# A two-layer perceiver step: mask branch turned round, index weights projected earlier, other fill matmuls, third score tile in the step of the sums

## The chip, the core and the metric

The kernel runs on one core of one Trainium2 chip. The metric is the device time of one execution in microseconds (us); the value of a kernel is the median of its runs. The engines that matter here are TensorE (PE in the profile, PEld its weight loads, PEldq and PEq its sequencer), VectorE (DVE), ScalarE (ACT), GpSimd (POOL) and SyncE (SP), which issues most of the transfers.

## The reference, cut to what matters

Two layers act on `x`, 2 batches of 128 rows of 128 numbers, with a context of 2 x 2048 rows. Each sublayer is added to `x`, and each sees a layer norm of it.

```
x = x + L0_xattn(norm(x), ctx)              # attention with the context, in the style of BiDAF
x = x + L0_attn(norm(x))                    # index heads pick the 32 best keys of 128 per row
x = x + L0_ffn(norm(x))                     # router, gelu
x = x + L1_xattn(norm(x), ctx, ctx, mask)   # 16 heads of 8, 128 queries, 2048 keys, mask of int32
x = x + L1_attn(norm(x))                    # rotary attention, 16 heads
x = x + L1_ffn(norm(x))                     # 8 experts, top 2
```

In `L0_attn` the index score of a row is a sum over 4 index heads of `weight * relu(q . k)`; the 32 largest are kept, and a softmax of the ordinary scores runs over them. In `L1_xattn` the scores are `q . k / sqrt(8)`, a masked key counts as minus infinity, and a softmax over 2048 keys weighs the values. In the inputs the mask is all ones.

## The kernel before

**Where things are.** Everything lives in SBUF; PSUM's 8 banks of 512 columns are handed from step to step by name. Each engine has a program of its own, written out by hand in the order in which it runs, and the engines meet in semaphores: `then_inc` on what produces, `wait_ge` on what consumes. An engine executes its list strictly in order, so whatever stands behind a wait waits too.

**The keys of L1_xattn** are projected in eight pieces of 512 columns (`keys(i)`, L1064), spread through the first 50 us. Each piece is split into three bf16 parts: the high part on ACT (`key_hi`, L440), rest and middle part on DVE (`key_rest`, L678), the low part on POOL (`key_lo`, L346). SP writes the parts of each batch to DRAM when all are there (`k_out`), and reads them back stacked by head (`stack(g)`, two heads each, `k_in`); `kst` holds a ring of four of the eight stacks.

**The index stage of L0_attn** (PE L1183 to L1245). PE projects index queries and keys, then the rotary query (`query_key(0)`), the products of the four index heads (`hs_ps`), the last key piece `keys(7)`, the index weights and the values (`iw_ps`), the rotary key (`query_key(1)`). ACT turns the products into relu, DVE weighs them with `iw`, takes the top 32 in four rounds (L804, L807), masks the logits (L812 to L815), and ACT takes the exponential. `values(i)` (L1162) are value projections of L1_xattn that fill PE meanwhile; `awake(n)` (L1049) issues n matmuls on constants whose results nobody reads.

**The branch.** DVE finds out whether any mask element is zero; PE loads that flag into a register (L1280) and takes one of two bodies of `wide_attention` (L1334), with and without mask. In the program the masked body stands first and the unmasked one behind it. The other engines run the same list in both cases.

**The wide attention** is `queries()` (L1282: the last value projections, fills, the layer norm's transposes, the query in three parts), then 16 units u, each a pair of heads of one batch. A unit has 8 score tiles m of 128 x 512 (`score`), which DVE reduces to a row maximum (L905), 4 steps n of 8 transposed scores (`score_t`), each an exponential on ACT over 1024 columns (L579), and 4 steps of weighing values (`weigh_values`), two steps later. The unit's maximum goes DVE L899, POOL L381 to L387, PE (`stack_queries_max`), ACT L558, and its rows of results go ACT L564 (`out_rows`), PE (`sum_rows`).

**The ring.** Score tiles and the maxima of units take turns in three PSUM banks. `ring_order` (L37) fixes the turn: an entry may be written when the entry three places before it has been read, a tile by DVE (`s_red`), a maximum by ACT (`qt`). Fourteen tiles (`S_FILL`) run ahead of step 0; then each step issues two.

## Time and profile before

| | us |
|---|---|
| median of 3 runs | 241.46 (240.93 to 242.4) |
| the profiled execution, its own time | 242.65 |
| its span, first to last instruction | 240.9 |
| PE busy | 205.0 |
| DVE busy | 151.4 |
| ACT busy | 126.4 |
| POOL busy | 43.7 |

The profile is of one execution. Busy time of PE holds matmuls that only fill, and its matmuls overlap, so it is no measure of how near PE is to its limit. The mean granted clock of TensorE over the span is 0.943 of 2.4 GHz; the clock has two levels, 1.2 and 2.4 GHz. In views in order of time the first number is the start in us from the span's start, the second the time taken by the whole row; a row can stand for several instructions (xN), and square brackets hold the idle time of that engine before it, and what ended it.

### The profile page before, as it was taken

How to read it: one execution, taken by the hardware profiler on the slowest of the kernel's cores; microseconds unless marked ns; L12 is line 12 of the kernel's file. 1: busy time of each engine (PE TensorE's matmuls, PEld its weight loads, DVE VectorE, ACT ScalarE, POOL GpSimd, SP SyncE). 2: the span in 40 equal slices, each digit the busy share in tenths (PEclk: the TensorE clock that was granted, in tenths of full speed). 3: DMA queues.
4: the chain of work that ended last, by engine and by line, in shares of the span. 5: the costliest groups of instructions: out<-in, count | busy, mean ns of one | idle time of the engine just before them, and what ended most of it. 6: DMA issues, size and time to landing. Idle time of an engine off the chain costs nothing.

```text
span 240.9 us, 4873 instructions
## 1 busy us (share of the span) xinstructions
PE 205.0 (85%) x1909; PEld 129.3 (54%) x1909; DVE 151.4 (63%) x364; ACT 126.4 (52%) x211; POOL 43.7 (18%) x109
## 2 busy tenths in 40 slices
PE   5979997799940899699999999999999688898875
PEld 4537885598530644345555555555554345465555
DVE  2575637396461028978888888888881237874360
ACT  2155435243170123467888888888889501483150
POOL 4001506230103000111111111111111014930100
PEclk9999999889996599959999999999999979999997
DMA  6999991076874000002532425100000000000000
GB/s 193 338 304 371 415 393 72 3 259 121 152 147 127 4 3 1 0 3 44 90 71 64 86 48 117 22 0 3 3 1 3 3 0 0 0 0 3 0 0 22
DMA packets 6480, 20.97 MB, mean 87 GB/s; under 512 B 1180, under 2 KB 2084, under 8 KB 5420
## 3 DMA queue, kind: packets, MB, share of 16 engines
q1 hardware_dynamic: 5880, 19.61, 29.2%
q10 hardware_dynamic: 576, 1.02, 1.2%
q8 instruction: 17, 0.28, 0.5%
q14 instruction: 7, 0.06, 0.1%
HBM read 17.35 MB, written 3.28 MB: 86 GB/s over the span
## 4 chain that ended last, share of the span: by engine, by line
PE 47%; issue 24%; ACT 8%; DVE 7%; POOL 7%; DMA 5%; POOLq 0%; SPq 0%; ACTq 0%; DVEq 0%
PE psum L1040 45%; DMA rows<-in_rows 4%; POOL ctxT L397 3%; ACT PT L579 3%; DVE pmx L905 3%; ACT P L564 2%; PE psum L1088 1%; DVE pm L684 1%; DMA first<-in_first 1%; DVE kres L669 1%; POOL rstd L338 1%; POOL kst L413 1%; POOL PT L361 1%; PE psum L1046 1%; ACT rt L525 1%
## 5 line engine op out<-in xcount | busy, mean ns | idle before, releaser
L905 DVE TENSOR_REDUCE pmx<-psum 128x1 f32<-128x512 f32 x128 | 79.6, 683 | 13.2 <-PE psum L1040 13.1
L579 ACT ACTIVATE PT<-psum 128x1024 f32<-128x1024 f32 x64 | 65.3, 1026 | 7.7 <-PE psum L1040 4.8
L1040 PE MATMUL psum<-kst,qs 51*128 51x512 bf16 x128 | 41.0, 394 | 1.7 <-DVE pmx L905 1.6
L1040 PE MATMUL psum<-PT,vext 128*32 128x256 f32 x512 | 42.0, 402 | 0.1
L1040 PE MATMUL psum<-qs,kst 51*128 51x128 bf16 x512 | 39.4, 222 | 0.0
L1040 PEld LDWEIGHTS psum<-qs,kst 51*128 51x128 bf16 x512 | 27.3, 96 | 2.6 <-ACT PT L579 1.6
L1040 PE MATMUL psum<-sel,identb 128*128 128x256 bf16 (+1 forms) x129 | 25.3, 329 | 0.0
L1040 PEld LDWEIGHTS psum<-kst,qs 51*128 51x128 bf16 x128 | 11.9, 94 | 24.4 <-DVE pmx L905 9.4
L381 POOL CAST mt<-nmx 128x2 bf16<-128x2 f32 x16 | 3.1, 193 | 92.3 <-DVE nmx L899 92.3
L1040 PE MATMUL psum<-wB,ctxT 128*128 128x128 f32 x64 | 10.2, 322 | 8.8 <-issue 8.8
L1040 PEld LDWEIGHTS psum<-sel,identb 128*128 128x128 bf16 x129 | 13.3, 104 | 6.5 <-issue 3.1
L1040 PEld LDWEIGHTS psum<-wB,ctxT 128*128 128x128 f32 x64 | 10.0, 234 | 10.1 <-issue 9.9
L1040 PE MATMUL psum<-cst,P 128*128 128x9 f32 x64 | 9.8, 262 | 6.3 <-ACT P L564 5.9
L349 POOL TENSOR_TENSOR kparts<-kres,kparts 128x512 bf16<-128x512 f32 x8 | 9.4, 1171 | 26.7 <-DVE kparts L676 26.7
L1040 PEld LDWEIGHTS psum<-PT,vext 128*32 128x32 f32 x512 | 10.3, 109 | 6.4 <-ACT PT L579 0.8
L558 ACT ACTIVATE qs<-psum 3x128 bf16<-3x128 f32 x32 | 8.6, 268 | 9.5 <-PE psum L1040 9.0
L1040 PEld LDWEIGHTS psum<-cst,P 128*128 128x128 f32 x64 | 8.3, 190 | 9.4 <-ACT P L564 8.9
L435 ACT ACTIVATE hT<-psum 128x256 f32<-128x256 f32 x6 | 2.3, 384 | 19.3 <-PE psum L1046 19.3
L486 ACT ACTIVATE vext<-psum 128x512 f32<-128x512 f32 x8 | 4.8, 597 | 13.8 <-PE psum L1040 13.8
L443 ACT ACTIVATE kparts<-psum,wB 128x512 bf16<-128x512 f32 x8 | 5.5, 687 | 10.3 <-PE psum L1040 10.3
L335 POOL TENSOR_SCALAR veps<-mv 128x2 f32<-128x2 f32 x6 | 1.5, 246 | 51.6 <-DVE mv L640 51.6
L669 DVE SCALAR_TENSOR_TENSOR kres<-psum,wB,kparts 128x512 f32<-128x512 f32 x8 | 6.0, 747 | 5.5 <-ACT kparts L443 4.9
(217 smaller groups left out, 309.3 us busy)
## 6 DMA issues: line engine op xcount, KB each, us to landing
k_stack_dram<-kparts SPq DMA_DIRECT2D x6, 512.0 KB, 5.7
kst<-k_stack_dram SPq DMA_DIRECT2D x16, 192.0 KB
ctxT<-in_ctxT SPq DMA_DIRECT2D x4, 512.0 KB, 6.4
kst<-in_mask SPq DMA_DIRECT2D x2, 1024.0 KB, 11.9
kst<-k_stack_dram SPq DMA_DIRECT2D x16, 128.0 KB
kst<-k_stack_dram SPq DMA_DIRECT2D x16, 64.0 KB
sel<-in_sel SPq DMA_DIRECT2D x1, 768.0 KB, 8.9
rows<-in_rows ACTq DMA_DIRECT2D x1, 583.5 KB, 9.6
```

What stands on the lines that cost most here:

```text
L338: pool.tensor_tensor(rstd[:, i, :], veps[:, i, :], half[:, :], ALU.pow).then_inc(sem("ln_rstd"), 1)
L349: pool.tensor_tensor(kparts[:, b, 2, k:k + 512], kres[:, i % 2, :], kparts[:, b, 1, k:k + 512], ALU.subtract).then_inc(sem("k_lo"), 1)
L381: pool.tensor_copy(at_part[0], nm).then_inc(sem("mt_part"), 1)
L397: pool.tensor_tensor(kbd[:, b, hs, :], kr4[:, 128 * b:128 * b + 128].unsqueeze(1).to_broadcast([128, 4, 128]), w("cst", "hm")[:, hs].unsqu ...
L443: act.activation(kparts[:, b, 0, k:k + 512], bank(6 + i % 2), ACT.Identity, bias=w("wB", "bk")).then_inc(sem("k_hi"), 1)
L486: act.activation(vext[:, o:o + 4 * G * VW].rearrange("p (m n) -> p m n", n=DH + 1)[:, :, 0:DH], bank(V_BANK[i]).rearrange("p (m n) -> p m ...
L558: act.activation(qs[p, g, b, :], ring_ps("max", u)[p, 0:128], ACT.Copy).then_inc(sem("qt"), 1)
L564: act.activation(out_at(u, VW), bank(6)[:, 0:ROW_AT + 256], ACT.Copy).then_inc(sem("o_rows"), 1)
L579: act.activation(pt_ring[:, n % 4, :], bank(2 + 2 * (n % 2), 2), ACT.Exp, scale=DH ** -0.5).then_inc(sem("p3"), 1)
L669: v.scalar_tensor_tensor(kres[:, i % 2, :], bank(6 + i % 2), w("wB", "bk"), kparts[:, b, 0, k:k + 512], ALU.add, ALU.subtract).then_inc(se ...
L905: v.tensor_reduce(pmx[:, u % 4, e, c:c + 1], ring_ps("tile", m), AX.X, ALU.max).then_inc(sem("s_red"), 1)
L1040: return pe.matmul(o, lhsT, rhs, start=start, stop=stop, **kw)
```

## The change

Seven edits, all in PE's, ACT's and DVE's lists.

- The unmasked body stands first behind the branch, and the masked one in the Else. Between the end of the unmasked body and what follows there is now a jump over the masked body.
- Index weights and values of L0_attn are projected right behind `query_key(0)`, in bank 4, ahead of the head products; `query_key(1)` comes ahead of `keys(7)`.
- `key_hi(7)` on ACT stands behind the relus and the biases of the rotary key, `key_rest(7)` on DVE behind the weighing of the index heads. The logits now wait for `k_res` 8 also, since they use bank 7.
- 28 fill matmuls before the transposes of the softmax become 10.
- In the fourteen tiles ahead of step 0, the fill matmul goes from tiles 1 to 7 to tiles 8 to 13.
- From step 6 on, every fourth step issues a third score tile ahead of `sum_rows`, and the step behind it one fewer.
- The maximum of unit 2 and later stands one place later in the ring.

```diff
@@ ring_order @@
-        if m >= S_FILL - 2 and (m - S_FILL + 2) % 8 == 0:
+        if m in (S_FILL - 2, S_FILL + 6):
             order.append(("max", (m - S_FILL + 2) // 8))
+        elif m > S_FILL + 7 and (m - S_FILL - 7) % 8 == 0:
+            order.append(("max", (m - S_FILL + 1) // 8))
         order.append(("tile", m))
@@ ACT @@
-            key_hi(7)
             for r in range(2):
                 act.wait_ge(sem("hs_ps"), r + 1)
...
                                bias=w("wC", bias)).then_inc(sem("qk_b"), 1)
+            key_hi(7)
@@ DVE @@
             rotate(qr, bank(0), w("wC", "bq"), w("wC", "bqs"), t1, t2, w("cst", "cos"), w("cst", "sin"), "rotated")
-            key_rest(7)
             v.wait_ge(sem("iw_ps"), 1)
-            v.tensor_tensor(iw[:, :, :], bank(7)[:, 256:256 + B * IH].rearrange("p (b h) -> p b h", b=B),
+            v.tensor_tensor(iw[:, :, :], bank(4)[:, 256:256 + B * IH].rearrange("p (b h) -> p b h", b=B),
...
                                                idx[(i - 1) % 2][:, b, :], ALU.mult, ALU.add).then_inc(sem("idx"), 1)
+
+            key_rest(7)
@@ PE @@
             query_key(0)
+            for b in range(B):
+                q = slice(128 * b, 128 * b + 128)
+                mm(bank(4)[:, 256 + IH * b:256 + IH * b + IH], hT[1][:, q], w("wC", "iw"))
+                ins = mm(bank(4)[:, q], hT[1][:, q], w("wC", "v"))
+            ins.then_inc(sem("iw_ps"), 1)
             pe.wait_ge(sem("index_T"), 3)
...
+            query_key(1)
             keys(7)
-            pe.wait_ge(sem("k_res"), 8)
-            for b in range(B):
...
-            query_key(1)
...
             pe.wait_ge(sem("V"), 1)
+            pe.wait_ge(sem("k_res"), 8)
...
-            awake(28, to=2, cols=256)
+            awake(10, to=2, cols=256)
...
                     if 1 <= m < G:
                         stack_queries(m)
+                    elif m >= G:
                         awake(1, to=6)
...
-                    if m < TILES:
+                    if m < TILES and (n < 4 or n % 4 != 3):
                         score(m)
...
                     if at >= 4 and at % 4 == 0:
+                        if m + 2 < TILES:
+                            score(m + 2)
                         sum_rows(at // 4 - 1)
...
-            with pe.If(any_masked != 0):
+            with pe.If(any_masked == 0):
+                wide_attention(False)
+            with pe.Else():
                 wide_attention(True)
-            with pe.Else():
-                wide_attention(False)
```

Where instructions stand. PE in the index stage, before (hT1,wC is a projection of the layer norm, PT0 twice an index head product, ctxT,wB 128x512 `keys(7)`, wC,hT1 index weights and values):

```order
L1040 MATMUL psum<-hT1,wC 128x256 x5
L1040 MATMUL psum<-PT0 128x128 x8
L1040 MATMUL psum<-ctxT,wB 128x512
L1040 MATMUL psum<-wC,hT1 128x4
L1040 MATMUL psum<-wC,hT1 128x128
L1040 MATMUL psum<-wC,hT1 128x4
L1040 MATMUL psum<-wC,hT1 128x128
L1040 MATMUL psum<-hT1,wC 128x256 x2
```

and with the change:

```order
L1043 MATMUL psum<-hT1,wC 128x256 x5
L1043 MATMUL psum<-wC,hT1 128x4
L1043 MATMUL psum<-wC,hT1 128x128
L1043 MATMUL psum<-wC,hT1 128x4
L1043 MATMUL psum<-wC,hT1 128x128
L1043 MATMUL psum<-PT0 128x128 x8
L1043 MATMUL psum<-hT1,wC 128x256 x2
L1043 MATMUL psum<-ctxT,wB 128x512
```

Index weights and values moved ahead of the head products, and the last key piece behind the rotary key.

PE around `sum_rows` (cst,P) in the unmasked body, before: the end of step 6, and step 7 up to its values (kst,qs is a score tile, qs,kst are transposed scores, identb,mt the maximum, PT,vext values):

```order
L1040 MATMUL psum<-qs,kst 128x128 x4
L1040 MATMUL psum<-cst,P 128x9 [waits o_rows]
L1040 MATMUL psum<-cst,P 128x9
L1040 MATMUL psum<-PT,vext 32x256 [waits p3]
L1040 MATMUL psum<-PT,vext 32x256 x3
L1040 MATMUL psum<-identb,mt 128x128 [waits mt,s_red]
L1040 MATMUL psum<-kst,qs 128x512 [waits s_red]
L1040 MATMUL psum<-qs,kst 128x128 [waits p3]
L1040 MATMUL psum<-qs,kst 128x128 x3
L1040 MATMUL psum<-kst,qs 128x512 [waits s_red]
L1040 MATMUL psum<-qs,kst 128x128 x4
```

and with the change:

```order
L1043 MATMUL psum<-qs,kst 128x128 x4
L1043 MATMUL psum<-kst,qs 128x512 [waits s_red]
L1043 MATMUL psum<-cst,P 128x9 [waits o_rows]
L1043 MATMUL psum<-cst,P 128x9
L1043 MATMUL psum<-PT,vext 32x256 [waits p3]
L1043 MATMUL psum<-PT,vext 32x256 x3
L1043 MATMUL psum<-identb,mt 128x128 [waits mt,s_red]
L1043 MATMUL psum<-qs,kst 128x128 [waits p3]
L1043 MATMUL psum<-qs,kst 128x128 x3
L1043 MATMUL psum<-kst,qs 128x512 [waits s_red]
L1043 MATMUL psum<-qs,kst 128x128 x4
```

One score tile moved from behind the maximum to ahead of the wait for `o_rows`.

## Rows read from the trace of the kernel before

**Rows 1.** The page, the chain that ended last, by engine.

```profile
PE 47%; issue 24%; ACT 8%; DVE 7%; POOL 7%; DMA 5%; POOLq 0%; SPq 0%; ACTq 0%; DVEq 0%
```

**Rows 2.** Sequencer instructions of two lines: count, ns min/median/max, start.

```profile
L1410 PEldq COMPARE_BRANCH  x1: 8633/8633/8633, 70.5 to 70.5; - x1
...
L88 SPq COMPARE_BRANCH  x1: 38/38/38, 240.5 to 240.5; - x1
```

**Rows 3.** The page, 40 slices of 6.02 us, in tenths.

```profile
PEclk9999999889996599959999999999999979999997
DMA  6999991076874000002532425100000000000000
```

**Rows 4.** The DMA queue of PE's instructions, 76.3 to 76.4 us: packets, MB, share.

```profile
q8 instruction: 1, 0.02, 81.2%
```

**Rows 5.** In order of time, from the branch to the first score tile.

```profile
73.18 0.94 DVE L646 TENSOR_SCALAR h<-x,mv,rstd 128x128 f32<-128x128 f32 x2 [0.98 <-POOL rstd L338]
...
79.19 3.79 PE L1040 MATMUL psum<-wB,ctxT 128*128 128x128 f32 x16 [8.75 <-issue]
...
84.91 0.38 PE L1046 MATMUL psum<-first,h 128*128 128x128 f32 x2
...
89.59 0.39 PE L1040 MATMUL psum<-kst,qs 51*128 51x512 bf16 x2
```

**Rows 6.** In order of time, the index stage.

```profile
42.16 1.71 PE L1040 MATMUL psum<-PT 64*128 64x128 f32 x16 [0.43 <-ACT PT L497]
...
44.97 0.69 ACT L443 ACTIVATE kparts<-psum,wB 128x512 bf16<-128x512 f32 x1 [2.85 <-PE psum L1040]
...
46.98 1.16 POOL L349 TENSOR_TENSOR kparts<-kres,kparts 128x512 bf16<-128x512 f32 x1 [4.68 <-DVE kparts L676]
...
48.25 0.17 DVE L779 TENSOR_TENSOR iw<-psum,rows 128x8 f32<-128x8 f32 x1 [1.35 <-PE psum L1040]
...
50.57 1.42 POOL L361 TENSOR_TENSOR PT<-PT,cst 128x256 f32<-128x256 f32 x2 [2.44 <-ACT PT L505]
50.62 0.48 DVE L804 MAX8 m<-PT 128x8 f32<-128x128 f32 x2
...
52.90 0.68 PE L1040 MATMUL psum<-PT 128*128 128x128 f32 x4
...
54.31 3.22 PE L1040 MATMUL psum<-sel,identb 128*128 128x256 bf16 x28
...
55.94 0.40 ACT L512 ACTIVATE ctxN<-ctxN,nmx 128x128 f32<-128x128 f32 x1 [0.28 <-DVE nmx L815]
```

**Rows 7.** In order of time, the tiles ahead of step 0, and the first rows of results.

```profile
91.22 0.38 PE L1040 MATMUL psum<-sel,identb 128*128 128x512 bf16 x1
...
91.53 0.39 PE L1040 MATMUL psum<-kst,qs 51*128 51x512 bf16 x1
...
96.80 5.47 DVE L905 TENSOR_REDUCE pmx<-psum 128x1 f32<-128x512 f32 x9
...
109.81 0.38 ACT L566 ACTIVATE P<-psum 128x256 f32<-128x256 f32 x1
```

**Rows 8.** In order of time by engine, one unit in the steady part.

```profile
143.72 0.61 PE L1040 MATMUL psum<-cst,P 128*128 128x9 f32 x4 [0.34 <-ACT P L564]
...
142.91 1.88 DVE L905 TENSOR_REDUCE pmx<-psum 128x1 f32<-128x512 f32 x3
...
143.28 0.39 ACT L564 ACTIVATE P<-psum 128x274 f32<-128x274 f32 x1
...
145.10 0.56 ACT L558 ACTIVATE qs<-psum 3x128 bf16<-3x128 f32 x2 [0.52 <-PE psum L1040]
145.71 3.25 ACT L579 ACTIVATE PT<-psum 128x1024 f32<-128x1024 f32 x3
```

**Rows 9.** In order of time, the last sums and the first transposes behind them.

```profile
191.56 0.61 PE L1040 MATMUL psum<-cst,P 128*128 128x9 f32 x4 [0.52 <-ACT P L564]
...
193.03 0.44 PE L1416 MATMUL psum<-first,ob 128*128 128x128 f32 x2 [0.85 <-DVE ob L931]
```

More of the change, by code:

```diff
@@ L776, in _ @@
             rotate(qr, bank(0), w("wC", "bq"), w("wC", "bqs"), t1, t2, w("cst", "cos"), w("cst", "sin"), "rotated")
-            key_rest(7)
             v.wait_ge(sem("iw_ps"), 1)
-            v.tensor_tensor(iw[:, :, :], bank(7)[:, 256:256 + B * IH].rearrange("p (b h) -> p b h", b=B),
+            v.tensor_tensor(iw[:, :, :], bank(4)[:, 256:256 + B * IH].rearrange("p (b h) -> p b h", b=B),
                             row("b_iw").unsqueeze(1).to_broadcast([128, B, IH]), ALU.add).then_inc(sem("iw"), 1)
-            v.tensor_tensor(V, bank(7)[:, 0:256].rearrange("p (b d) -> p b d", b=B),
+            v.tensor_tensor(V, bank(4)[:, 0:256].rearrange("p (b d) -> p b d", b=B),
                             row("a0_bv").unsqueeze(1).to_broadcast([128, B, D]), ALU.add).then_inc(sem("V"), 1)
@@ L1203, in _ @@
                 ins.then_inc(sem("hs_ps"), 1)
+            query_key(1)
             keys(7)
-            pe.wait_ge(sem("k_res"), 8)
-            for b in range(B):
-                q = slice(128 * b, 128 * b + 128)
-                mm(bank(7)[:, 256 + IH * b:256 + IH * b + IH], hT[1][:, q], w("wC", "iw"))
-                ins = mm(bank(7)[:, q], hT[1][:, q], w("wC", "v"))
-            ins.then_inc(sem("iw_ps"), 1)
-            query_key(1)
             pe.wait_ge(sem("rotated"), 1)
```

## Prediction, made before the changed kernel ran

> **What bounds the kernel now.** I read first the chain that ended last [rows 1]: PE has 47% of the span, and 24% is "issue", time in which an engine waited for nothing that the profile shows. So I looked for where PE's sequencer stands still by itself. It is one instruction: the compare-and-branch on the mask flag holds PE for 8.63 us from 70.5 on, while a comparing branch of SyncE at the end takes 0.04 us [rows 2]. Next the page's slices [rows 3]: TensorE is granted about half its clock (1.2 of 2.4 GHz) in the two slices that hold the branch and what follows (72.3 to 84.3 us), and again in the slice from 102.4 to 108.4, in the ramp of the attention. The DMA row shows 7 and 4 tenths in the slices up to 78.3, and 0 in those around 190. Then the order of time, in four places: branch to first score tile [rows 5], index stage [rows 6], ramp [rows 7], one steady unit [rows 8]. From about 110 to 180 us the attention repeats every 5.58 us (six units between the `out_rows` at 109.81 and at 143.28) [rows 7, 8], with ACT idle 0.52 us before the maximum's copy and PE idle 0.34 us before the sums [rows 8]: neither is full, they wait for each other in turn.
>
> **The branch.** The taken jump passes the masked body. One packet of PE's instruction queue moves 5.8 us into it, at 76.3, and lasts 1.3 us (81.2% of 16 engines in 0.1 us) [rows 4]; the branch ends 2.9 us after that packet's start. I read this as a fetch that stood 5.8 us behind the key stacks' transfers, which fill the queues up to 78.3 [rows 3]. With the unmasked body next in line the branch falls through: I price it by the short branch [rows 2] and count **-8.6**. What comes behind it, two value projections and six fills, took 5.72 us (79.19 to 84.91) at half the clock [rows 5]. PE now idles for half a us instead of 8.75, so the clock should stay; at full speed these take at least half, 2.86, and with the latencies in them some 3.5: **-2.2**. DVE's normalised rows end at 74.12 [rows 5] and the transposes need them; moved by the index stage below they are there at 71.5, just when PE arrives, so no more is to be had here. From there to the first score tile it is 4.68 us (84.91 to 89.59) as before.
>
> **The same jump at the end.** The unmasked body now ends in a jump over the masked one. PE's list is free at 191.6 (sums) and is next wanted at 193.03 (transposes) [rows 9], so 1.46 us of the jump are covered by DVE. Its price is in no row, since no far jump runs here in quiet; below it is bounded by the 2.9 us from packet start to branch end, above by the whole 8.63. DMA is at 0 tenths there [rows 3], so I take the lower end and 0.5 for getting the packet on its way, 3.4: exposed 1.9, **+1.9**. PE then stands still for 4 us, and the half-clock slice there (193) may last into the next projections: **+0.5**.
>
> The Trainium skill (Runtime: NRT & Kernel Launch, Instruction fetch mechanics) says that a taken branch whose target lies outside the two pages at hand forces a fetch of the target page before execution goes on. The trace agrees [rows 2, 4], and by this rule the edit moves a stall, it does not remove one. What it gives for the sum are the two terms above.
>
> **The index stage.** Before, ACT waits 2.85 us for the last key piece with the relus queued behind it, and the index weights reach DVE only at 48.25, through bank 7 and that same key piece [rows 6]; topk starts at 50.62, which is 2.37 us of weights, values and weighing later. Now the weights cost PE four products ahead of the heads (0.9 us); the heads take 1.71 us, from 42.16 before [rows 6] and so from about 42.7 now, the second relu starts near 44.9, and the weighing ends near 46.6. `key_rest(7)` follows on DVE: its input is copied by ACT behind the rotary biases, by 46.8, and the pair takes 1.2 us, so topk starts at 48.1, 2.5 us earlier. The key's low part on POOL (1.16 us) now stands ahead of the rotary key's turn, which took 2.33 us to the logits (50.57 to 52.90) [rows 6]: logits at 51.6, 1.3 us earlier, needed by DVE at about 52.1. The exponentials end at 56.4 (second one from 55.94), but the transposes come at 57.4, behind 28 fills of 3.22 us [rows 6]. Ten fills take 1.15 us: 54.31 - 1.3 + 1.15 = 54.2, and the exponentials are there by 54.1. At best **-3.2**. PE now idles some 2.4 us between value projections and logits, and an idle of this size can cost it the clock, as before behind a shorter one (the two slices at 8 tenths from 42 to 54) [rows 3]; everything from the logits to the transposes would then take twice as long, and leave -0.9. I take **-2.6**, nearer the upper row. Key parts go to DRAM 1.1 us later; the last stack lands 1.1 later than 78.3, and the first score tile, which needs only the first of four stacks, comes at about 76.
>
> **The ramp.** Tiles 1 to 7 come every 0.97 us (89.59 to 91.53 for two). Of this a fill is 0.31 (91.22 to 91.53) [rows 7]. Without it 0.66; DVE reduces a tile in 0.60 (nine in 5.47, the last one's latency off) [rows 7]. DVE begins 0.4 us behind the first score tile [rows 5], and has one small maximum of 0.25 to take in between, so its tile 8 would begin at 90.0 + 8 x 0.60 + 0.25 = 95.1 instead of 96.80, **-1.7**. Fills at tiles 8 to 13 make PE's pace 0.63 (0.31, and 0.32 for a tile), beside DVE's 0.60: nothing. They lie where PE was idle before the half-clock slice. If the clock stays, DVE sets the pace: tile 22 reduced at 96.80 + 15 x 0.60 + 0.2 = 106.0, step 5 and its exponential (1.03) behind it, so `out_rows` at 107.5 in place of 109.81 [rows 7], **-2.3**.
>
> **The third tile.** In a unit PE runs without a pause from the sums to step 9, and ACT has 0.17 us of idle in three exponentials (3.25, where three of its mean of 1.026 make 3.08) because step 9 is late [rows 8]. The tile costs PE 0.22 us (512 columns at 2.4 GHz) and now sits in the 0.34 us in which PE waits for ACT. So step 9 comes 0.22 earlier, of which ACT can use 0.17; its idle of 0.52 hangs on sums, values and maximum, and stays. 13 units: **-2.2**. Against it: the tile needs a bank that DVE leaves at 143.59 (first of three reductions from 142.91) [rows 8], so it may push the sums back by 0.13 and leave nearly nothing; range 0 to -2.9. The later place of the maximum in the ring asks for one more reduced tile, which DVE has done by then.
>
> **Sum.** -8.6 - 2.2 + 1.9 + 0.5 - 2.6 - 1.7 - 2.3 - 2.2 = **-17.2**. The profiled execution took 242.65 (span 240.9), 1.2 above the median; 242.65 - 17.2 = 225.4, against the median 241.46 - 17.2 = 224.3. I forecast **224.3**.
>
> **Rivals.** About 1% (2.4 us) is what a measurement of this kernel tells from no change.
> - [...] +2.3 and up to +1.7: 226.6 to 228.3. 16%.
> - *The jump at the end costs as much as the branch did*: 8.63 - 1.46 = 7.2 instead of 1.9, 229.6. For it: the only far jump measured took that. Against: the queues are empty there. 8%.
> - *The jump at the end is free*, its page fetched while PE waits for the sums: 221.9. 6%.
> - *Stacks come late.* The first score tile is 13 us earlier, the keys 1.1 later; if the stacks land together at 79.4 instead of one by one, the attention starts 3.3 later: 227.6. 4%.
> - *The change doesn't do what it says*: the branch stalls though it falls through, as the page behind it must be fetched through the same full queues. Then -8.6 and -2.2 go: 235.1. Against: a sequential page was fetched at the stage before without a stall. 5%.
> - *Slower than before*: a fetch costs 8.6 us whatever the queues hold, and falling through pays it too. Then both terms above go, the jump costs +5.3 more, and the page behind its target another 8.6 less the 3 that earlier work covers. -17.2 + 10.8 + 5.3 + 5.6 = +4.5: 246. It decides once the stalls at the two places exceed 17.2 us over what I count. 4%. With the first two of these alone the time is 240.4, no change: 2%.
>
> By the Trainium skill (Advanced Engine Details and Errata, Control Flow Timing) a branch that always jumps takes about 51 ns and a comparing one about 108; the trace's 38 ns row agrees in size, its 8633 ns row does not. Were the jump at the end to cost that, the sum would be the third rival's.
>
> **How the numbers follow.** The forecast's own case has 55% and, from the bounds of its terms, 221.5 to 227.5. Adding the clock, the dear jump and the late stacks takes the range to 230.5: **221.5 to 230.5**, with some 13% outside. Faster by over 1%: 93%; within 1%: 3%; slower: 4%.
>
> **What would show it.** In the changed profile: a compare-and-branch under 0.3 us near 68; first score tile near 76; PEclk at 9 in the branch's slices and the ramp; tiles 1 to 7 at 0.61 to 0.66 us; units at 5.4 instead of 5.58; PE's transposes behind the last sums 3.4 us after them, not 1.46; the first softmax transposes near 54.2. It would be wrong if a branch stalls for microseconds at the start, or if a unit is longer than 5.58 us.

## The result, and the profile after

The changed kernel took **231.43 us** (median of 4 runs, 230.84 to 232.36), the kernel before, run beside it, 241.55 (4 runs, 240.93 to 242.4). The ratio is 0.958, with a 95% interval of 0.954 to 0.963: 10.1 us faster. The forecast was 224.3 with a range of 221.5 to 230.5. The sign was right, the size was not: 7 of 17 expected microseconds did not come, and the time lies above the range. The profiled execution took 231.47 (span 229.7), 11.2 less than that of the kernel before, which had lain 1.1 above its median; so between the two traces 6 us are missing.

The page after: clock and DMA in 40 slices of 5.74 us, and the chain that ended last, by engine.

```profile
PEclk9999999999999999999999999999999799999976
DMA  6999994016886200151415150000000000000000
...
PE 30%; issue 29%; DVE 24%; POOL 9%; DMA 5%; POOLq 0%; ACT 0%; SPq 0%; ACTq 0%; DVEq 0%
```

Against [rows 3] the clock no longer falls in the branch's slices or in the ramp; it is low in one slice behind the end of the attention (178.0 to 183.7) and again in the last two. In the chain DVE has gone from 7% to 24% [rows 1]: the score tiles' reductions now stand between PE's products. That already points at the steady part.

PE's sequencer, the two branches (count, ns shortest/median/longest, start of the first and last), and PE in order of time from the branch to the first score tiles.

```profile
L1416 PEldq COMPARE_BRANCH  x2: 88/1684/3279, 67.9 to 177.0; - x2
```

```profile
68.02 2.04 PE L1043 MATMUL psum<-wB,ctxT 128*128 128x128 f32 x16 [0.21 <-issue]
...
71.48 0.44 PE L1049 MATMUL psum<-first,h 128*128 128x128 f32 x2
...
76.22 0.39 PE L1043 MATMUL psum<-kst,qs 51*128 51x512 bf16 x2
...
76.97 0.39 PE L1043 MATMUL psum<-kst,qs 51*128 51x512 bf16 x1
```

The compare-and-branch holds PE for 88 ns instead of 8633 [rows 2]. The value projections and fills behind it take 3.46 us (68.02 to 71.48) instead of 5.72 [rows 5], at the full clock. The first score tile stands at 76.22 instead of 89.59, 13.37 us earlier.

The end of the attention in PE's order of time; behind it, from the same view, two rows of the last stage.

```profile
177.03 0.61 PE L1043 MATMUL psum<-cst,P 128*128 128x9 f32 x4 [0.52 <-ACT P L566]
180.38 0.69 PE L1422 MATMUL psum<-first,ob 128*128 128x128 f32 x2 [2.73 <-issue]
...
219.79 2.70 PE L1043 MATMUL psum<-rsel,E 8*128 8x256 f32 x8 [0.51 <-DVE rsel L1028]
...
223.27 3.78 PE L1043 MATMUL psum<-wG,PT 128*128 128x128 f32 x16
```

The jump over the masked body takes 3.28 us (the second branch of the row above, from 177.0 on), and the transposes come 3.35 us behind the start of the last sums, not 1.47 [rows 9].

Last the steady unit, PE in its order of time around the sums at 128.27, and ACT through the next unit.

```profile
127.95 0.39 PE L1043 MATMUL psum<-kst,qs 51*128 51x512 bf16 x1 [0.19 <-DVE pmx L908]
128.27 0.61 PE L1043 MATMUL psum<-cst,P 128*128 128x9 f32 x4
```

```profile
133.40 0.39 ACT L566 ACTIVATE P<-psum 128x274 f32<-128x274 f32 x1
...
135.38 0.56 ACT L560 ACTIVATE qs<-psum 3x128 bf16<-3x128 f32 x2 [0.67 <-PE psum L1043]
135.99 3.25 ACT L581 ACTIVATE PT<-psum 128x1024 f32<-128x1024 f32 x3
139.14 0.39 ACT L566 ACTIVATE P<-psum 128x274 f32<-128x274 f32 x1
```

ACT's copies of the result rows come every 5.735 us (from 99.00 to 139.14 seven units apart), before every 5.58 [rows 7, 8]: each unit has become **longer by 0.155 us**, where the forecast had it shorter by 0.17. The lone tile at 127.95 waits 0.19 us for DVE and then holds PE for 0.32, and only then come the sums, which used to wait for ACT alone. The sums stand 0.60 us behind ACT's copy of P instead of 0.44 [rows 8], from there on everything stands later, and ACT idles 0.67 us before the maximum's copy instead of 0.52.

Where the 11.2 us between the two spans lie:

| stretch | before | after | moved | forecast |
|---|---|---|---|---|
| to the first score tile | 89.59 | 76.22 | -13.37 | -13.4 |
| to the first result rows (ramp) | 20.22 | 17.04 | -3.18 | -4.0 |
| to the last sums (steady units) | 81.75 | 83.77 | +2.02 | -2.2 |
| to the transposes (jump) | 1.47 | 3.35 | +1.88 | +1.9 |
| to the end of the span | 47.87 | 49.32 | +1.45 | +0.5 |

### The profile page after: what moved, and what is told of

It reads as the page before. It is cut to its first block, busy times and chain, and to the rows that moved or that the text cites. A ratio compares the mean times of both kernels' runs of the same rounds, so it can differ in the third digit from the quotient of the medians.

```text
span 229.7 us, 4837 instructions
## 1 busy us (share of the span) xinstructions
PE 202.8 (88%) x1890; PEld 124.2 (54%) x1890; DVE 152.7 (66%) x364; ACT 126.3 (55%) x211; POOL 43.7 (19%) x109
## 3 DMA queue, kind: packets, MB, share of 16 engines
HBM read 17.35 MB, written 3.28 MB: 90 GB/s over the span
## 4 chain that ended last, share of the span: by engine, by line
PE 30%; issue 29%; DVE 24%; POOL 9%; DMA 5%; POOLq 0%; ACT 0%; SPq 0%; ACTq 0%; DVEq 0%
PE psum L1043 28%; DVE pmx L908 18%; DMA rows<-in_rows 4%; POOL ctxT L399 3%; POOL kparts L351 2%; POOL rstd L340 1%; DVE pm L686 1%; DMA first<-in_first 1%; DVE kres L671 1%; DVE h L648 1%; DVE kparts L678 1%; PE psum L1091 1%; POOL kst L415 1%; POOL PT L363 1%; DVE nmx L902 1%
## 5 line engine op out<-in xcount | busy, mean ns | idle before, releaser
L908 DVE TENSOR_REDUCE pmx<-psum 128x1 f32<-128x512 f32 x128 | 80.7, 683 | 10.9 <-PE psum L1043 10.7
L1043 PE MATMUL psum<-kst,qs 51*128 51x512 bf16 x128 | 42.4, 382 | 3.1 <-DVE pmx L908 3.0
L1043 PE MATMUL psum<-PT,vext 128*32 128x256 f32 x512 | 40.7, 391 | 0.1
L1043 PE MATMUL psum<-qs,kst 51*128 51x128 bf16 x512 | 36.2, 218 | 0.0
L1043 PEld LDWEIGHTS psum<-qs,kst 51*128 51x128 bf16 x512 | 24.4, 94 | 3.4 <-ACT PT L581 1.6
L1043 PE MATMUL psum<-sel,identb 128*128 128x256 bf16 (+1 forms) x110 | 22.0, 326 | 0.0
L1043 PEld LDWEIGHTS psum<-sel,identb 128*128 128x128 bf16 x110 | 11.2, 103 | 6.6 <-issue 2.5
L1043 PE MATMUL psum<-ctxT,kparts 128*128 128x512 f32 x16 | 8.3, 611 | 1.1 <-DVE P L975 0.6
L1043 PEld LDWEIGHTS psum<-ctxN,PT 128*128 128x128 f32 x68 | 8.4, 192 | 1.3 <-issue 0.7
L1043 PE MATMUL psum<-ctxN,PT 128*128 128x128 f32 x68 | 9.1, 277 | 0.0
L1043 PEld LDWEIGHTS psum<-wB,ctxT 128*128 128x128 f32 x64 | 7.8, 192 | 1.9 <-issue 1.8
```

Of the source, the lines that this page charges most:

```text
L908: v.tensor_reduce(pmx[:, u % 4, e, c:c + 1], ring_ps("tile", m), AX.X, ALU.max).then_inc(sem("s_red"), 1)
L1043: return pe.matmul(o, lhsT, rhs, start=start, stop=stop, **kw)
```

## Experiments

All were run against the kernel before. A kernel's own runs scatter by up to 2.6% (one run of e6 lies far outside), so beside the medians I read the time from one of ACT's result copies to the next: in the steady part of a trace it repeats to 0.01 us. "Unit" below is this time. The first question was why the third tile costs.

**e1, the third tile taken back.** The ring's order, the steps and the place of the sums as in the kernel before; branch, index stage and ramp as changed.

```
-                    if m < TILES and (n < 4 or n % 4 != 3):
+                    if m < TILES:
                         score(m)
...
-                        if m + 2 < TILES:
-                            score(m + 2)
                         sum_rows(at // 4 - 1)
```

> The changed kernel with the third tile taken back: tiles two a step as in the kernel before, the maximum's place in the ring as before; branch, index stage and ramp stay changed. Theory A (the tile that stands ahead of the sums waits for a bank that DVE frees late and holds the sums back, 5.73 us a unit where 5.58 were before): units return to 5.58, 13 x 0.15 = 2.0 us less than the changed kernel's 231.4, so 229.5. Theory B (the units are longer for another reason, the earlier start of the attention or the shorter ramp): units stay at 5.73 and the time at 231.4. The prediction's own term (the third tile saves 2.2 us) would give 233.6.

Measured: 229.72 (228.99 to 231.13), ratio 0.958 (0.950 to 0.965); units of 5.58. By its ratio e1 cannot be told from the changed kernel (0.958 too); the unit tells them apart. The loss belongs to the third tile and its ring order, not to the early start or the ramp.

**e2, the tile behind the sums**, one line lower.

```
-                        if m + 2 < TILES:
-                            score(m + 2)
                         sum_rows(at // 4 - 1)
+                        if m + 2 < TILES:
+                            score(m + 2)
```

> The changed kernel with one line moved: the third tile right behind the sums and no longer ahead of them, the order of the ring the same. Theory A: what costs is the wait ahead of the sums; behind them the bank is free by the time PE gets there, the sums come as early as before, units at 5.4 to 5.5 and a time of 228 to 229.5. Theory C (the later place of the maximum in the ring makes the maximum wait for one more reduced tile and so delays ACT): units stay at 5.73, 231.4. A tile behind the sums delays the values by 0.22, which then may eat what was to be gained: 5.6, 230.

**e3, the ring's order alone:** the tile in its old step, the maximum behind it.

```
-                    if n % 4 == 3 and n // 4 + 1 < UNITS:
-                        stack_queries_max(n // 4 + 1)
-                    if m < TILES and (n < 4 or n % 4 != 3):
+                    if n == 3:
+                        stack_queries_max(1)
+                    if m < TILES:
                         score(m)
+                    if 3 < n < STEPS - 1 and n % 4 == 3:
+                        stack_queries_max(n // 4 + 1)
...
-                        if m + 2 < TILES:
-                            score(m + 2)
```

> The changed kernel with the tile back in its old step, but with the maximum behind it in the ring and in PE's list, as in the changed kernel. Theory A: nothing stands ahead of the sums, but the maximum comes 0.2 us later in PE's list in each unit than in e1; ACT waits for it, so 5.6 to 5.75 a unit, 229.5 to 231.5. Theory C: the ring order alone carries the loss, the same 5.73 and 231.4 as the changed kernel. If it is as e1 within 0.5 us the ring order costs nothing.

Measured: e2 234.37 (231.82 to 235.15), e3 232.69 (232.28 to 235.89); units of **5.895 in both**, longer than in the changed kernel. Theory A's numbers for e2 fell: the sums did come as early as before (0.45 us behind ACT's copy), and the unit grew all the same. Theory C got 5.73 wrong too. PE in e3, one unit, from the sums on (ACT's copy of P starts at 131.05):

```profile
131.50 0.61 PE L1043 MATMUL psum<-cst,P 128*128 128x9 f32 x4 [0.35 <-ACT P L566]
132.04 0.64 PE L1043 MATMUL psum<-PT,vext 128*32 128x256 f32 x8
132.61 0.39 PE L1043 MATMUL psum<-kst,qs 51*128 51x512 bf16 x1
132.93 0.23 PE L1043 MATMUL psum<-identb,mt 128*128 128x128 bf16 x1
133.09 0.41 PE L1043 MATMUL psum<-qs,kst 51*128 51x128 bf16 x7
133.33 0.38 PE L1043 MATMUL psum<-kst,qs 51*128 51x512 bf16 x1
...
133.63 0.64 PE L1043 MATMUL psum<-PT,vext 128*32 128x256 f32 x8
```

There is no idle behind the sums, so no bank is waited for and no maximum's term. The tile takes 0.32 us of PE by itself (132.61 to 132.93), and the step that lost it is not one bit shorter: from 133.09 to the values at 133.63 it is 0.54 us, as long as a step with two tiles, in the same view of e1:

```profile
135.44 0.39 PE L1041 MATMUL psum<-kst,qs 51*128 51x512 bf16 x1
135.44 0.44 PE L1041 MATMUL psum<-qs,kst 51*128 51x128 bf16 x5
135.67 0.38 PE L1041 MATMUL psum<-kst,qs 51*128 51x512 bf16 x1
135.72 0.33 PE L1041 MATMUL psum<-qs,kst 51*128 51x128 bf16 x3
135.98 0.64 PE L1041 MATMUL psum<-PT,vext 128*32 128x256 f32 x8
```

Here the tile and the transposed products **start together**, at 135.44: the tile uses rows 0 to 63 of the array (p is 64 times e, and e is 0), `score_t(n, 1)` rows 64 to 127. The second tile and `score_t(n, 0)` pair the other way round. So a tile inside a step was free, and any place where it has no partner costs a third of a microsecond: 5.895 is 5.58 + 0.32. The new theory (F) says that the third tile lost its partner.

**e4, the third tile in the kernel before**, with its ring order, and nothing else of the change.

> The kernel before with the third tile and its ring order alone. Theory A or C: 13 units x 0.15 = 2.0 us more than before, 243.5. Theory B: the loss needs the other edits, 241.5 or less. The prediction's own term would give 239.3.

Measured: 242.88 (240.18 to 244.74) beside 240.49, too wide for a verdict; units of 5.735 in the trace. The 0.155 us a unit come with this edit alone, whatever else is changed.

**e6, the halves swapped**, on e1: both kinds of product stay, only the pairs are broken.

```
-                        score_t(n, 1)
+                        score_t(n, 0)
...
-                        score_t(n, 0).then_inc(sem("st_done"), 1)
+                        score_t(n, 1).then_inc(sem("st_done"), 1)
```

> The version of e1 with the two transposed score products of a step in the other order, so that each score tile that stands ahead of one uses the same half of the rows as it. Theory F (a tile of 51 rows runs beside the transposed products of the other half for nothing: in e1 two tiles and eight such products take 0.54 us where their columns alone would make 0.86; hence taking a tile out of a step saves nothing, and alone ahead of the sums it costs 0.31): at least one tile a step loses its partner, 0.2 to 0.3 us a step of 1.11, units at 6.4 to 6.8 instead of 5.58, 13 to 19 us longer in all, 243 to 249. Rival G (the step's length is set by its count of instructions or by ACT, not by which halves run together): 5.58 a unit and 229.7.

Measured: 238.8 (median of 10; nine lie between 237.8 and 239.3, the tenth took 299.87 at a mean granted clock of 0.719), 9.1 us above e1; the ratio is 1.000 (0.995 to 1.004) where e1 has 0.958; units of 6.215. One step in PE's order:

```profile
134.06 0.39 PE L1041 MATMUL psum<-kst,qs 51*128 51x512 bf16 x1
134.29 0.22 PE L1041 MATMUL psum<-qs,kst 51*128 51x128 bf16 x1
134.30 0.39 PE L1041 MATMUL psum<-kst,qs 51*128 51x512 bf16 x1
134.34 0.56 PE L1041 MATMUL psum<-qs,kst 51*128 51x128 bf16 x7
134.84 0.64 PE L1041 MATMUL psum<-PT,vext 128*32 128x256 f32 x8
```

The first tile now runs 0.23 us by itself before anything joins it, and the step's products take 0.78 us instead of 0.54. Four steps make 0.96 a unit, of which PE's wait of 0.34 before the sums swallows a part: 0.63 in the unit. I had expected 0.8 to 1.2, for I had forgotten this wait. The same instructions in the other order cost 9 us: rival G falls, the pairing is shown.

The Trainium skill (TensorE: Matmul & The Clock Gate, Part 3: Packing small matmuls) says that products of few rows which lie in different row groups run at the same time in the array. The traces agree: 0.54 us with the partner, 0.78 without.

**e12, the tile together with its partner.** The changed kernel, and ahead of the sums also the transposed product that ran beside this tile.

```
                         if n % 4 == 0:
                             pe.wait_ge(sem("qt"), 2 * (n // 4) + 2)
-                        score_t(n, 1)
+                        if n < 4 or n % 4 != 3:
+                            score_t(n, 1)
...
                             score(m + 2)
+                        if n + 1 < STEPS:
+                            pe.wait_ge(sem("p3"), n)
+                            score_t(n + 1, 1)
                         sum_rows(at // 4 - 1)
```

> The changed kernel, and with the third tile ahead of the sums also the transposed product of the other half that used to run beside it in the next step. Theory F (a tile alone costs 0.31, with its partner the pair costs 0.27 and takes 0.27 out of the next step): counted from ACT's copy of P, the pair from 0.29 to 0.56, sums 0.55, values 0.57, maximum 0.17, the other pair 0.27: 2.41 with what lies behind it, in place of 2.58 in the changed kernel (copy to the exponential of the step) less 0.0 to 0.1 of waiting: units at 5.40 to 5.50 instead of 5.735, 227.4 to 228.7. Rival A (the wait for the bank ahead of the sums is what costs): the sums come even later than in the changed kernel, units at 5.73 or more, 231.4.

Measured: 228.77 (226.65 to 228.85), ratio 0.948 (0.940 to 0.957); units of 5.535, 0.20 shorter than in the changed kernel. PE in its order, around the sums:

```profile
127.11 0.39 PE L1043 MATMUL psum<-kst,qs 51*128 51x512 bf16 x1 [0.19 <-DVE pmx L908]
127.11 0.40 PE L1043 MATMUL psum<-qs,kst 51*128 51x128 bf16 x4
127.44 0.61 PE L1043 MATMUL psum<-cst,P 128*128 128x9 f32 x4
...
128.55 0.23 PE L1043 MATMUL psum<-identb,mt 128*128 128x128 bf16 x1
128.71 0.39 PE L1043 MATMUL psum<-kst,qs 51*128 51x512 bf16 x1
128.72 0.39 PE L1043 MATMUL psum<-qs,kst 51*128 51x128 bf16 x4
129.04 0.64 PE L1043 MATMUL psum<-PT,vext 128*32 128x256 f32 x8
```

The wait for the bank is the same 0.19 and the sums come as late as in the changed kernel (0.6 us behind ACT's copy), yet the unit is shorter, since the next step is now 0.33 us (128.71 to 129.04) and not 0.54. Rival A would have had 5.73 or more. ACT's three exponentials take 3.06 us here and not 3.25, so what the prediction wanted of the third tile is got; but the sums come 0.16 later than with two tiles a step, which eats nearly all of it, and the tile with its partner gains 0.045 a unit. In this kernel DVE still has 23% of the chain, so that share goes with the wait for the bank and does not measure the loss.

**e10, the maximum's product right behind the sums**, on e7 (below), as a probe of what a unit's length hangs on.

```
-                    if n % 4 == 3 and n // 4 + 1 < UNITS:
-                        stack_queries_max(n // 4 + 1)
+                    if n == 3:
+                        stack_queries_max(1)
...
                         sum_rows(at // 4 - 1)
+                        if n // 4 + 1 < UNITS:
+                            stack_queries_max(n // 4 + 1)
```

> The version of e7 with the product for the unit's maximum right behind the sums instead of behind the values; its place in the ring is the same. Theory L (the length of a unit hangs on what PE does between ACT's copy of P and the product of the maximum, one to one: 0.32 more made units 5.90, 0.16 more 5.735): the product comes 0.57 earlier, ACT's idle of 0.52 goes, then PE's own work of 5.24 a unit is the bound: 5.25 to 5.35, 13 x 0.3 = 3.9 us less, 228.7 - 3.9 = 224.8. Rival M (the maximum's product waits for POOL's terms or for the bank, DVE's pace is the bound): 5.45 to 5.58, 227 to 228.7.

Measured: 227.22 (226.11 to 227.35), units of 5.51, 0.07 shorter. ACT in its order:

```profile
127.02 0.39 ACT L564 ACTIVATE P<-psum 128x274 f32<-128x274 f32 x1
...
128.20 0.56 ACT L558 ACTIVATE qs<-psum 3x128 bf16<-3x128 f32 x2
129.38 3.25 ACT L579 ACTIVATE PT<-psum 128x1024 f32<-128x1024 f32 x3 [0.61 <-PE psum L1041]
132.53 0.39 ACT L564 ACTIVATE P<-psum 128x274 f32<-128x274 f32 x1
```

Theory L missed: the idle before the maximum's copy is gone, but 0.61 us of it stands again before the exponential behind it. The time lies where rival M had it, for another reason: DVE idles 0.56 us in this unit, and the maximum's product stands right behind the sums with no wait for POOL's terms (127.95), so neither is the bound. The loop that sets the unit runs from ACT's copy of P over sums, values and the **whole** of step 3 on PE back to ACT, 2.36 us, and then two steps of PE at 1.11 and one exponential. Outside the 0.34 us in which PE waits for the copy it is busy all the time. To move a product inside the loop gained 0.07; to take one out, or to have it run beside another, is what would shorten it.

**The branch.** e5 is the kernel before with the branch turned round alone.

```
-            with pe.If(any_masked != 0):
-                wide_attention(True)
-            with pe.Else():
-                wide_attention(False)
+            with pe.If(any_masked == 0):
+                wide_attention(False)
+            with pe.Else():
+                wide_attention(True)
```

> The kernel before with the branch turned round and nothing else. Theory D (the jump's stall is gone at the start and a quiet jump is paid at the end): the compare-and-branch under 0.1 us, the first score tile at 74.2 (normalised rows of DVE) + 4.7 = 78.9 instead of 89.6, that is -10.7; at the end PE's transposes 3.3 us behind the last sums, +1.9: 241.5 - 8.8 = 232.7. Rival E (part of the 13.4 us that the changed kernel gained up to the first score tile needs the index stage's edits because transfers or DVE come late without them): first score tile at 82 or later, 236. Ramp and units as before, half the clock again from tile 12 on.

Measured: 236.69 (233.85 to 238.31), ratio 0.978 (0.968 to 0.988). DVE's first reduction of a score tile starts at 78.93, before at 90.02: 11.1 us earlier, close to the 10.7 expected. The changed kernel has it at 76.64, and the 2.3 us between them are what the index stage gave. But the median is 4 us above the forecast (the middle of its three shortest runs, 234.75, is 2 above), and the gain on the kernel before run beside it (239.79) is 3.1 us, 5.4 by the ratio, where 8.8 were expected. PE in its order behind the jump, in the one execution that has a trace:

```profile
184.32 0.69 PE L1416 MATMUL psum<-first,ob 128*128 128x128 f32 x2 [2.90 <-issue]
...
187.85 0.59 PE L1040 MATMUL psum<-sel,identb 128*128 128x256 bf16 x2 [2.62 <-issue]
```

One fill behind the jump's target PE stands still for another 2.62 us, and in both stretches one packet of PE's instruction queue moves (at 181.9 and 185.5). I read it as a second page that was not there yet. The packet alone is no proof of it, since in the changed kernel one moves at 181.0 too and PE goes on. This execution was the longest of the five, 238.31, and the shortest took 233.85; whether the others have the second stall no trace shows. Behind the transposes the trace is 4.3 us longer than that of the kernel before, so 1.7 us stay unexplained beside the stall. In none of the traces of the eight other kernels with the jump in this place (the changed one, e1 to e3, e6, e8, e9, e12) is there such a second stall. Whether it comes with e5's layout of the code or by chance was not tried.

**e7, all that PE does behind the attention inside both branches**, on e1, so that the jump stands behind PE's last product (`rest()` holds that code, unchanged).

```
             with pe.If(any_masked == 0):
                 wide_attention(False)
+                rest()
             with pe.Else():
                 wide_attention(True)
+                rest()
```

> The version of e1 with all that PE does behind the attention written into both branches, so that the jump over the masked body comes behind PE's last product. Theory D: PE's transposes stand 1.46 us behind the last sums again instead of 3.4, the part behind comes 1.9 earlier; the jump of 3.3 us then begins at PE's last product, about 2.7 us before the end of the span, and may stick out by 0.6: 228.4, or 227.8 where it is hidden. Rival H (the jump's 3.3 us come whatever stands behind it, or PE's list loses more by pages that are not there): no gain, 229.7 or more.

Measured: 228.75 (227.76 to 229.62) beside 229.72 of e1, ratio to before 0.954 (0.946 to 0.962). The transposes stand at 1.47 us behind the start of the last sums again (3.48 in e1). The jump now takes 3.58 us from 219.8 on, beside the last products, and nothing waits for it. The output's transfer is issued at 223.63 instead of 226.37, 2.74 earlier, but lands 3.1 us later instead of 1.9, so the span is only 1.4 shorter. A packet of PE's instruction queue moves half a us behind that issue, which may be what delays it; with the same layout it took 3.0 in e10 and 1.9 in e11 and e13, so the cause is open. Rival H falls by the trace; the two ratios overlap and do not decide it.

**The ramp's fills.** e8 puts the old fills back into e1, e9 takes all out.

```
                         stack_queries(m)
-                    elif m >= G:
                         awake(1, to=6)
```

> The version of e1 with a fill behind each of the tiles 1 to 13 as in the kernel before. Theory I (seven fills at 0.22 us each are on the path, and the clock is full in the ramp for the engine was never idle ahead of it, whatever the fills): +1.5, 231.2, ramp tiles at 0.97, clock full up to the first unit. Rival J (the fills in tiles 1 to 7 hold no one up because DVE sets the pace): 229.7. Rival K (the clock in the ramp hangs on these fills): half the clock somewhere in the ramp in one of the two, 2 us between them.

The words above are wrong in one point: the kernel before has, and e8 has, a fill at tiles 1 to 7 only; there is none at 8 to 13.

```
                         stack_queries(m)
-                    elif m >= G:
-                        awake(1, to=6)
```

> The version of e1 without any fill in the ramp. In e8, with fills at tiles 1 to 7 alone, TensorE idled in 1.4 of the 3 us from 84 to 87 (tiles 8 to 13) and had half its clock from 88.9 to 95.3, and the first out_rows came 3.1 us later behind the first score tile than in e1. Theory K (the fills at tiles 8 to 13 carry the clock): here too about half the clock from tile 20 on, first out_rows at some 18.3 us behind the first score tile instead of 16.6, 231.4. Rival I (the fills at 1 to 7 did the harm, for they come late and DVE runs behind them): clock full, 16.6 as in e1, 229.7.

Measured: e8 231.51 (230.37 to 233.29), ratio 0.967 (0.958 to 0.976); e9 231.19 (231.02 to 231.63), ratio 0.952 (0.947 to 0.958); e1 229.72, ratio 0.958. The ratio puts e9 below e1 and the median above it, so the whole time does not decide, and the traces must. From DVE's first tile to the first result rows it is 16.62 us in e1, 17.54 in e9, 19.76 in e8 and 19.79 in the kernel before. PE's clock in stretches of 1 us of e8 (stretch, length, PE busy and products, granted clock, DMA share, GB/s):

```profile
84.00:85.00 1.00, 0.60 (x4) 1.00 0.00 0
85.00:86.00 1.00, 0.62 (x2) 1.00 0.00 0
86.00:87.00 1.00, 0.42 (x2) 1.00 0.00 0
...
89.00:90.00 1.00, 0.80 (x11) 0.54 0.05 16
90.00:91.00 1.00, 1.00 (x13) 0.50 0.00 0
```

In the tiles without a fill PE is busy 1.64 of 3 us, and from 89 to 95 it has half its clock; e9 too loses it there (0.5 in the slice from 86.2 to 91.9), e1 does not. In the ten traces with fills at tiles 8 to 13 the clock is full there, in the five without (the kernel before, e4, e5, e8, e9) it falls. So theory K holds: the fills at tiles 8 to 13 carry the clock, worth 0.9 us (K had 1.7 for e9). They are not free, they stretch DVE's nine reductions from 5.46 to 5.74 us. And theory I holds for the other half: the fills at tiles 1 to 7 were on the path, 1.46 us by DVE's tile 8.

**e11, fills in the last stage**, on e10: three more ahead of the router's transposes, two behind them.

```
                 pe.wait_ge(sem("rt_max"), 2)
-                awake(3, to=7)
+                awake(6, to=7)
...
                 ins.then_inc(sem("rwT_ps"), 1)
+                awake(2, to=7)
```

> The version of e10 with five more fills of 0.22 us where PE idles 0.86 and 0.51 us ahead of and behind the router's transposes of the last stage. The changed kernel ran its last products at half the clock (7.26 us from the selected weights on, where e8 with the full clock took 4.97). Theory N (those idles drop the clock): full clock to the end, up to 2.3 us less than e10 where e10 has it at half, otherwise the same. Rival (the clock drops for an idle further ahead, 0.93 us before the normalised rows): as e10.

Measured: 224.01 (222.58 to 227.25), ratio 0.921 (0.913 to 0.929), 3.2 us below e10. The last sixteen products of PE, in e11 and in e10:

```profile
216.15 2.05 PE L1041 MATMUL psum<-wG,PT 128*128 128x128 f32 x16
```

```profile
218.01 3.67 PE L1041 MATMUL psum<-wG,PT 128*128 128x128 f32 x16
```

The profiled execution of e11 had a mean clock of 0.992 and full clock to its last product. Its span is 4.6 us shorter than e10's (220.8 and 225.4), and only 2.3 of that lie in the last stage, from the router's wide products to PE's last one (8.79 us for 11.06): e10 had half the clock from 211 to 214 and again from 218 on. Another 1.0 lies ahead of the first score tile (75.99 for 76.95), where e10 lost the clock in the index stage and e11 did not, and 1.1 in the transfer of the output. So theory N's "up to 2.3" fits the stage, and the 3.2 us between the medians are not the fills' alone. Of e11's four runs the two with a clock of 0.99 and 1.00 took 222.6, the two with 0.977 took 225.4 and 227.3; where these lost it is in no trace.

**e13, all that helped together**: e12 with the edits of e7, e10 and e11.

> The kernel of e12 with PE's list behind the attention inside both branches (e7), the maximum's product right behind the sums (e10) and the fills of the last stage (e11). Theory F: units at 5.35 to 5.45 instead of 5.51 in e11, 13 x 0.1 = 1 to 2 us less: 222 to 223, below e11's 224.0. Rival A: units at 5.51 or more, 224 or more; the maximum now needs one more reduced tile and may wait for it.

Measured: 223.31 (median of 6, 221.89 to 227.58) beside 242.03, ratio 0.926 (0.919 to 0.934); units of 5.445, within what theory F gave. By the units it should be 0.8 us below e11. The intervals of the two ratios (e11: 0.913 to 0.929) overlap, so which of them is the faster is not settled; both are faster than the changed kernel by some 3%.

## Why the prediction was wrong

**The branch, and the clock behind it (-8.6, -2.2): right**, with the two together as forecast: the first score tile was to come near 76 and came at 76.22, the branch fell through in 0.088 us. Rivals of a stall that stays did not happen.

**The jump at the end (+1.9): right, by two errors that cancel.** I had 0.5 us to the packet and 2.9 from it to the end; the packet of PE's instruction queue moves at 177.9, 0.9 us into the jump, and the jump ends 2.4 later. The sum was to be 3.4 and is 3.28, exposed 1.88. The dear jump (8.63) and the free one are both excluded, the second by the 2.73 us "issue" in front of the transposes. By the Trainium skill's rule (Runtime: NRT & Kernel Launch, Instruction fetch mechanics) that a taken branch out of the pages at hand must fetch its target, the stall moved and was not removed: the trace agrees, with 3.28 us where the DMA engines were quiet against 8.63 where they were full.

**The clock behind the jump (+0.5): another place.** The four projections behind it take 1.22 us before and after, for the kernel before had half its clock there as well. But the last stage, from the selected weights (219.79) to PE's last product, takes 7.26 us instead of 6.05, since half the clock now covers all of it: 1.2 of the 1.45 us. e8, which has this part word for word, kept the clock into its last products and needed 4.97. Why the same products got the full clock there and half of it here is open. I had priced the clock only where the change touches the program.

**The index stage (-2.6): right in this trace, with luck in the clock.** Topk starts at 48.33 (forecast 48.1), the logits at 51.92 (51.6), the first softmax transpose at 54.72 (54.2), 2.64 earlier than before. PE in its order:

```profile
51.92 0.68 PE L1043 MATMUL psum<-PT 128*128 128x128 f32 x4 [2.68 <-issue]
...
54.72 0.30 PE L1234 MATMUL psum<-first,ctxN 128*128 128x128 f32 x1
```

The idle of 2.68 us did not cost the clock here. But of the eleven other traces with the same index stage (e1 to e3, e6 to e13) eight fall to half the clock in this idle or within 3 us behind it: in e1 it is 0.50 from 52 to 54, and the first transpose comes 4.12 us behind the logits instead of 2.80. So both cases of the forecast occur with the same code, 1.3 us apart where it had -3.2 and -0.9, and this trace had the good one.

**The ramp (-1.7 and -2.3): mechanism right, size off**, -3.18 in all. The first part gave 1.46: without the fill a tile comes every 0.755 us, not 0.66, for among the stacks' products a fill costs 0.22 us and not the 0.31 that I had taken from its row. The second gave 1.7, of which e9 shows 0.9 to hang on the fills at tiles 8 to 13; there DVE's pace is 0.64 instead of 0.61. The clock stayed full here; to lose it cost 0.9 in e9, where I had priced 2.3.

**The third tile (-2.2): the step that failed.** It gave +2.02, 4.2 of the 6 us that were missing. "The tile costs PE 0.22 us (512 columns at 2.4 GHz) and now sits in the 0.34 us in which PE waits for ACT. So step 9 comes 0.22 earlier": the second sentence is wrong. Step 9 came no earlier, for the tile had cost nothing where it stood, beside the transposed products of the other half of the rows, and 0.32 where it was put. The rows were to be had in the trace of before, where in a step two rows of PE have the same start:

```profile
145.00 0.39 PE L1040 MATMUL psum<-kst,qs 51*128 51x512 bf16 x1
145.00 0.44 PE L1040 MATMUL psum<-qs,kst 51*128 51x128 bf16 x5
```

I had read [rows 8] for what waits and had not looked at what overlaps. The bound that I gave, "nearly nothing", let the wait for the bank push the sums back by 0.13, and that was about right: 0.19 of wait and 0.32 of tile, in place of the 0.34 that PE idled before, push them back by 0.17 (0.16 in the rows). What was to pay for it, the shorter step, did not come. So the sign turned, and no end of my range for this term (0 to -2.9) allowed for it. With the partner moved too, the unit is 0.2 us better (e12), but still only 0.045 better than two tiles a step.

Of what was to show it, the branch, the first tile, the clock, the transposes at the end and, half a us late, those of the softmax came as written. The tiles 1 to 7 did not (0.755 for 0.61 to 0.66), and the units did not (5.735 for 5.4); a unit over 5.58 was named as what would make the prediction wrong, and did.

## What to carry to other kernels

Before a product of PE is moved, ask what runs beside it. Where two rows of PE start at the same time, as the tile and the transposed products here, taking one of them away may free nothing: here the step stayed at 0.54 us, and the moved tile cost 0.32. It is moved together with its partner or left alone. A wait that looks like a free slot has to be measured from the release of what will fill it, here a bank 0.19 us later. And a stall that depends on what the queues carry is priced where it will stand.

## What the runs showed of the hardware

- The same ten products of a step take 0.54 us when each tile stands ahead of transposed products in the other half of the rows, and 0.78 when these use the same half (e1, e6). A tile alone between other products takes 0.31 to 0.32 (e2, e3 and the changed kernel).
- A jump over the masked body took 3.28 to 3.79 us in thirteen traces, all where the kernel's data queues were quiet, and 8.63 beside the key stacks' transfers; the same instruction falling through took 0.088. In e5 a second stall of 2.62 us followed one fill behind the jump's target.
- With the same code and the same idle of some 2.7 us ahead of the logits (index stage), TensorE fell to 0.50 of its clock in eight of twelve traces and kept it in four.
- The clock of the last stage differed between kernels that have it word for word: sixteen products took 2.60 us in e8 and 3.78 in the changed kernel, and 2.05 in e11 with five more fills.
